# Keys and values of attention in rings of six chunk places, with half of the next head loaded in mid-head

## What was changed

Keys and values get six places of one chunk (1024 keys) each, used in a ring: chunk c of head h lies in place (4h + c) mod 6. Chunks 0 and 1 of the next head are loaded during blocks 5 to 8 of a head, in quarter pieces, one after every second transpose: keys in blocks 5 and 6, values in blocks 7 and 8. Chunks 2 and 3 are loaded at the head's change as before, behind the last use of chunks 0 and 1 of the old head. Bias and q have two buffers instead of three and are loaded one group ahead in the first block of a group. The row buffers between VectorE and ScalarE are seven instead of eight.

```diff
--- before.py
+++ after.py
@@ -18,7 +18,9 @@
 QB = 2 * P
 TPQ = QB // P
 NBQ = T // QB
-RINGS = 3
+RINGS = 2
+SLOTS = 6
+PARTS_EARLY = 4
 JT = T // P
 BINS = 8
 THRESHOLDS = [-1.5, -1.0, -0.5, 0.0, 0.5, 1.0, 1.5]
@@ -71,9 +73,20 @@
 
 
 
-def load_k_chunk(sp, k_dram, k_sb, h, c, loaded):
-    keys = slice(c * CH, (c + 1) * CH)
-    sp.dma_start(k_sb[:, :, keys], k_dram[h, :, :, keys]).then_inc(loaded, 16)
+def slot_of(h, c):
+
+    return (h * CPT + c) % SLOTS
+
+
+def arrived(h, c):
+
+    return 16 * (1 + (PARTS_EARLY if c < SLOTS - CPT else 1) * h)
+
+
+def load_k_chunk(sp, k_dram, k_sb, h, c, loaded, part=0, parts=1):
+    wide = CH // parts
+    at, first = slot_of(h, c) * CH + part * wide, c * CH + part * wide
+    sp.dma_start(k_sb[:, :, at:at + wide], k_dram[h, :, :, first:first + wide]).then_inc(loaded, 16)
 
 
 def load_q(sp, q_dram, q_sb, group, loaded):
@@ -645,12 +658,13 @@
            k_sb, q_sb, lw, lh, k_loaded, q_loaded, bias_loaded):
     NBLK = HEADS * NBQ
     GROUPS = HEADS * NB
-    LAP = 3 * B // QB
+    LAP = RINGS * B // QB
     STEPS = TPQ * CPT
     JPC = CH // P
     PER_GROUP = B // QB
     BEHIND = CPT
     PAIRS = 3
+    ROWS = STEPS - 1
     EXP_LAG, LOW_LAG, WEIGH_LAG = 5, 6, 13
     TILES_PER_STEP = JT // STEPS
     COPY_STEP, TURN_STEP, ADD_STEP, SEE_STEP, SUM_STEP = 5, 5, 5, 7, 6
@@ -658,13 +672,14 @@
     TAIL_LAG = 8
     PAIRS_PER_BLOCK = STEPS // 2
     FIRST_LAG, FIRST_STEP = 3, 3
+    FIRST_EARLY = 5
 
     with ExitStack() as ctx:
         def sb(name, shape, dt=F32):
             return ctx.enter_context(nc.sbuf_tensor(name, shape, dt))
 
-        v_sb = sb("a_v", [P, JT * 2 * DH], F16)
-        rows = [sb(f"a_rows{i}", [P, CH]) for i in range(STEPS)]
+        v_sb = sb("a_v", [P, SLOTS * JPC * 2 * DH], F16)
+        rows = [sb(f"a_rows{i}", [P, CH]) for i in range(ROWS)]
         pos = {c: sb(f"a_pos{c}", [P, CH]) for c in range(CPT)}
         r_both = [sb(f"a_r{i}", [P, JPC, 2, P], F16) for i in range(CPT)]
         p_both = [[sb(f"a_p{i}{c}", [P, BY_DMA, 2, QB], F16) for c in range(CPT)] for i in range(2)]
@@ -720,8 +735,9 @@
 
             return like % PER_GROUP * TPQ + t
 
-        def v_half(j, s):
-            return v_sb[:, (2 * j + s) * DH:(2 * j + s + 1) * DH]
+        def v_half(h, j, s):
+            at = slot_of(h, j // JPC) * JPC + j % JPC
+            return v_sb[:, (2 * at + s) * DH:(2 * at + s + 1) * DH]
 
         def behind(n, like, s, lag):
 
@@ -747,9 +763,10 @@
                     h, b = divmod(group, NB)
                     return dram[b * B:(b + 1) * B, h * DH:(h + 1) * DH].rearrange("(k p) d -> p k d", p=P)
 
-                def load_v(h, c):
-                    own = slice(c * 2 * CH, (c + 1) * 2 * CH)
-                    sp.dma_start(v_sb[:, own], v_dram[h, :, own]).then_inc(v_loaded[c], 16)
+                def load_v(h, c, part=0, parts=1):
+                    wide = 2 * CH // parts
+                    at, first = slot_of(h, c) * 2 * CH + part * wide, c * 2 * CH + part * wide
+                    sp.dma_start(v_sb[:, at:at + wide], v_dram[h, :, first:first + wide]).then_inc(v_loaded[c], 16)
 
                 def load_bias(group):
                     load_bias_group(sp, rel_dram, lw[group % RINGS], lh[group % RINGS], group, bias_loaded[group % RINGS])
@@ -772,18 +789,32 @@
                                            r_both[c][:, 0:BY_DMA, :, :].rearrange("p j s k -> p (j s k)")) \
                       .then_inc(turned[c], 16)
 
+                def early(n, s):
+
+                    h, b = divmod(n, NBQ)
+                    if h + 1 < HEADS and FIRST_EARLY <= b < FIRST_EARLY + 4 and s % 2 == 1:
+                        c, part = divmod((b - FIRST_EARLY) % 2 * PARTS_EARLY + s // 2, PARTS_EARLY)
+                        if b < FIRST_EARLY + 2:
+                            if h and s == 1:
+                                sp.wait_ge(scored, h * NBQ * STEPS)
+                            load_k_chunk(sp, k_dram, k_sb, h + 1, c, k_loaded[c], part, PARTS_EARLY)
+                        else:
+                            if h and s == 1:
+                                sp.wait_ge(weighed, h * NBQ * STEPS)
+                            load_v(h + 1, c, part, PARTS_EARLY)
+
                 def next_k(n, c):
 
                     h, b = divmod(n, NBQ)
-                    if b == NBQ - 1 and h + 1 < HEADS:
-                        sp.wait_ge(scored, n * STEPS + (TPQ - 1) * CPT + c + 1)
+                    if b == NBQ - 1 and h + 1 < HEADS and c >= SLOTS - CPT:
+                        sp.wait_ge(scored, n * STEPS + (TPQ - 1) * CPT + c - (SLOTS - CPT) + 1)
                         load_k_chunk(sp, k_dram, k_sb, h + 1, c, k_loaded[c])
 
                 def next_v(n, c):
 
                     h, b = divmod(n, NBQ)
-                    if b == 0 and 0 < h < HEADS:
-                        sp.wait_ge(weighed, (n - 1) * STEPS + 2 * (c + 1))
+                    if b == 0 and 0 < h < HEADS and c >= SLOTS - CPT:
+                        sp.wait_ge(weighed, (n - 1) * STEPS + 2 * (c - (SLOTS - CPT) + 1))
                         load_v(h, c)
 
                 load_k_chunk(sp, k_dram, k_sb, 0, CPT - 1, k_loaded[CPT - 1])
@@ -793,27 +824,28 @@
                     load_v(0, c)
                 load_x(0)
                 for n in range(NBLK + 2):
-                    next_k(n, 0)
                     for s in range(STEPS):
+                        if s < CPT // 2:
+                            next_k(n, CPT // 2 + s)
                         if n < NBLK:
                             turn(n, s)
-                        if 0 <= s < CPT - 1:
-                            next_k(n, s + 1)
-                        if s % 2 == 1:
-                            next_v(n, s // 2)
+                            early(n, s)
+                        if s in (2, 4):
+                            next_v(n, CPT // 2 + s // 2 - 1)
                         last = n % PER_GROUP == PER_GROUP - 1
                         group = n // PER_GROUP
                         if s == 2 and last and group >= 1:
                             store_out(group - 1)
                             if group < GROUPS:
                                 load_x(group)
-                        if s == 3 and last and group + 2 < GROUPS:
+                        if s == 3 and not last and 1 <= group < GROUPS - 1:
                             sp.wait_ge(biased, group * PER_GROUP * STEPS + BEHIND)
-                            load_bias(group + 2)
-                        if s == 4 and last and group + 2 < GROUPS:
+                            load_bias(group + 1)
+                        if s == 4 and not last and 1 <= group < GROUPS - 1:
                             sp.wait_ge(scored, group * PER_GROUP * STEPS)
-                            ring = (group + 2) % RINGS
-                            load_q(sp, q_dram, q_sb[ring], group + 2, q_loaded[ring])
+                            ring = (group + 1) % RINGS
+                            load_q(sp, q_dram, q_sb[ring], group + 1, q_loaded[ring])
+
             @block.gpsimd
             def _(pool):
                 def position(n, like, s):
@@ -855,14 +887,15 @@
                     if s == 0 and like % PER_GROUP == 0:
                         pe.wait_ge(q_loaded[group % RINGS], 16 * (lap + 1))
                     if t == 0:
-                        pe.wait_ge(k_loaded[c], 16 * (n // NBQ + 1))
+                        pe.wait_ge(k_loaded[c], arrived(n // NBQ, c))
                     if like * STEPS + s >= PAIRS + CPT:
                         pe.wait_ge(lo_done, g + 1 - PAIRS - CPT)
                     elif like * STEPS + s >= PAIRS:
                         pe.wait_ge(biased, g + 1 - PAIRS + BEHIND)
                     q = slice(tile_of(like, t) * P, (tile_of(like, t) + 1) * P)
                     for half in range(CH // B):
-                        k = slice(c * CH + half * B, c * CH + (half + 1) * B)
+                        at = slot_of(n // NBQ, c) * CH + half * B
+                        k = slice(at, at + B)
                         out = score_of(like, s)[:, half * B:(half + 1) * B]
                         mm = split_product(pe, out, q_sb[group % RINGS][:, 0, q], q_sb[group % RINGS][:, 1, q],
                                            k_sb[:, 0, k], k_sb[:, 1, k], True, True)
@@ -873,7 +906,7 @@
                     if s == 0 and like >= 1:
                         pe.wait_ge(o_copied, n)
                     if s % 2 == 0:
-                        pe.wait_ge(v_loaded[c], 16 * (n // NBQ + 1))
+                        pe.wait_ge(v_loaded[c], arrived(n // NBQ, c))
                         pe.wait_ge(turned[c], 16 * TPQ * (n + 1))
                         pe.wait_ge(tail_copied, n * PAIRS_PER_BLOCK + CPT // 2 + c // 2 + 1)
                     for i in range(TILES_PER_STEP):
@@ -882,7 +915,7 @@
                             p_hi, p_lo = [p_both[like % 2][c][:, j % JPC, i, :] for i in range(2)]
                         else:
```

(8 more changed lines are left out.)

## The program it belongs to

```python
def _L0_conv_ref(fmap, w_qkv, rel_height, rel_width):
    qkv = jnp.einsum('oc,bchw->bohw', w_qkv, fmap)
    q, k, v = map(to_heads, jnp.split(qkv, 3, axis=1))      # 4 heads x 4096 x 128
    q = q * SCALE
    sim = jnp.einsum('bhid,bhjd->bhij', q, k)
    sim = sim + rel_pos_bias(q, rel_height, rel_width)      # lw + lh, each 64 wide
    attn = jax.nn.softmax(sim, axis=-1)
    out = jnp.einsum('bhij,bhjd->bhid', attn, v)
    return out.transpose(0, 1, 3, 2).reshape(b, HEADS * DH, H, W)

x = x + _L0_conv_ref(_ln_c(x), L0_conv_w_qkv, L0_conv_rel_height, L0_conv_rel_width)
t = _to_tokens(x)
t = t + _L0_ffn_ref(_ln_t(t), L0_ffn_W)                     # one of 8 weight matrices per token
x = _from_tokens(t, x)
```

## Baseline

| | us |
|---|---|
| median of 3 runs | 2032.41 |
| lowest, highest | 2032.03, 2035.68 |
| the profiled execution's own time | 2034.61 |
| its span in the trace | 2032.8 |

### Profiler output for the unedited kernel

One profiled execution on the slowest core, in us unless ns is written; L12 is line 12 of the kernel. 1 busy time (PEld: TensorE's weight loads), 2 busy tenths in 40 slices (PEclk: granted clock), 3 DMA queues, 4 the chain that ended last, 5 costly groups with the idle time before them and its releaser, 6 DMA issues. The chain is left out here.

```text
span 2032.8 us, 36801 instructions
## 1 busy us (share of the span) xinstructions
PE 1888.8 (93%) x12710; PEld 1309.2 (64%) x12710; DVE 1628.7 (80%) x2807; ACT 1490.7 (73%) x2112; POOL 1123.7 (55%) x767
## 2 busy tenths in 40 slices
PE   4999999799999999999999899999989999996797
PEld 3777777366666666666666566666656666664454
DVE  5564564699989988999998889999988999996564
ACT  3333554599989887999998889999978999995111
POOL 3110221666666665666666666666656766660464
PEclk9999999899999999999999999999999999998799
DMA  6764796799999999999999999999999999997752
GB/s 210 224 202 141 248 320 208 182 179 193 179 188 188 186 217 206 178 190 185 186 184 211 210 186 189 190 188 186 196 216 183 193 185 188 197 180 139 269 166 89
DMA packets 1094966, 394.10 MB, mean 194 GB/s; under 512 B 980606, under 2 KB 1071230, under 8 KB 1093760
## 3 DMA queue, kind: packets, MB, share of 16 engines
q1 hardware_dynamic: 1080704, 347.65, 86.3%
q0 software_dynamic: 14080, 44.10, 6.7%
HBM read 89.62 MB, written 69.24 MB: 78 GB/s over the span
## 5 line engine op out<-in xcount | busy, mean ns | idle before, releaser
L825 POOL TENSOR_TENSOR a_pos<-bias_by_column,bias_by_row 128x1024 f32<-128x1024 f32 x512 | 973.1, 1901 | 521.4 <-DVE a_tops L996 457.0
L1012 DVE SCALAR_TENSOR_TENSOR a_r<-a_pair,a_r 128x1024 f16<-128x1024 f32 x512 | 624.7, 1220 | 95.3 <-ACT a_r L954 87.5
L996 DVE CUSTOM_DVE_ANT_0 a_rows<-a_pair,a_pos 128x1024 f32<-128x1024 f32 x512 | 625.2, 1221 | 50.8 <-PE a_pair L70 33.3
L944 ACT ACTIVATE a_pair<-a_rows,a_neg_top,scales 128x1024 f32<-128x1024 f32 x512 | 619.4, 1210 | 46.1 <-DVE a_tops L996 45.5
L954 ACT ACTIVATE a_r<-a_pair 128x1024 f16<-128x1024 f32 x512 | 522.7, 1021 | 49.2 <-issue 21.6
L68 PE MATMUL a_o<-a_p,a_v 128*128 128x256 f16 x1792 | 489.9, 273 | 37.1 <-DMA a_p<-a_r 37.1
L70 PE MATMUL a_o<-a_p,a_v 128*128 128x256 f16 x1792 | 490.1, 274 | 0.0
L69 PE MATMUL a_o<-a_p,a_v 128*128 128x256 f16 x1792 | 490.0, 273 | 0.0
L68 PE MATMUL a_pair<-k,q 128*128 128x512 f16 x1024 | 391.2, 382 | 27.4 <-DVE a_r L1012 11.0
L69 PE MATMUL a_pair<-k,q 128*128 128x512 f16 x1024 | 391.0, 382 | 0.0
L70 PE MATMUL a_pair<-k,q 128*128 128x512 f16 x1024 | 390.6, 381 | 0.0
(11 more groups left out here) (172 smaller groups left out, 2376.2 us busy)
## 6 DMA issues: line engine op xcount, KB each, us to landing
p_w_raw<-w_bins POOLq DMA_DIRECT2D x64, 256.0 KB, 4.4
rel_products<-p_rel SPq DMA_DIRECT2D x32, 512.0 KB, 5.0
p_x<-x_t SPq DMA_DIRECT2D x8, 1024.0 KB, 6.9
q_halves<-p_out SPq DMA_DIRECT2D x32, 256.0 KB, 3.5
k_halves<-p_out SPq DMA_DIRECT2D x32, 256.0 KB, 2.7
v_halves<-p_out SPq DMA_DIRECT2D x32, 256.0 KB, 2.2
w_halves<-p_w_out POOLq DMA_DIRECT2D x32, 256.0 KB, 3.8
q<-q_halves SPq DMA_DIRECT2D x32, 256.0 KB, 3.9
```

Source lines behind the costliest of these rows:

```text
L825: pool.tensor_tensor(pos[c][:, :].rearrange("p (x y) -> p x y", y=SIDE), lw[own][:, k, :].unsqueeze(1).to_broadcast([P, CH // SIDE, SIDE]) ...
L944: act.activation(weights_of(like, s)[:, :], rows[s][:, :], ACT.Exp, bias=neg_top[:, t:t + 1], scale=scales[:, TRUE_LOGITS:TRUE_LOGITS + 1] ...
L996: dve.tensor_tensor_reduce(rows[s][:, :], score_of(like, s)[:, :], pos[c][:, :], 1.0, -3.0e38, ALU.add, ALU.max, tops[:, t, c:c + 1]) \
L1012: dve.scalar_tensor_tensor(out=r_both[c][:, :, 1, :], in0=weights_of(like, s)[:, :].rearrange("p (j k) -> p j k", k=P), scalar=2.0 ** P_UP ...
```

## On the chip

| | before | after |
|---|---|---|
| median of 4 runs, us | 2032.48 | 2002.22 |
| lowest, highest | 2032.03, 2035.68 | 2001.49, 2005.32 |
| span of the profiled execution, us | 2032.8 | 2000.8 |

The account below looks back on a forecast made before the run. The prediction took TensorE to set the pace through attention. Keys -9, separated bias burst -3 and quarter pieces +4 summed to -8 us, or 2024; the likeliest case was put at 2023 us, range 1998 to 2031.

Parts of the forecast that it names:

- Waits for keys at a head's start: At head starts, TensorE's three waits of 3.0 us for key chunks should go: -9.3 us by windows, -8.1 to -9.0 by waits.
- The group's wait for transposed weights: In each two-block group, the bias burst stays ahead of the same transpose; most of 1.2 us stays, 30 groups give -3 us.
- all 37 us go: 1990: Case where the store's and input load's queue time fully feeds the group wait: all 37 us go, 1990 us; no chance given.
- Quarter pieces: Pieces of 0.6 us queue time beside the bias burst, in two blocks of each of three heads: +3.6 us.
- That seven row buffers suffice: Between VectorE and ScalarE, seven row buffers are enough because exponentials run five steps behind the bias; no size given.

## Looking back

### Why the prediction was wrong

The forecast was a gain of 9 us, to 2023 us; the kernel gained 30, to 2002. The direction was right, and two terms were mis-sized, with opposite signs: moving the bias and q loads was to give 3 us and gave 39.8, keys and quarter pieces together were to give 5.4 us and cost 9.1.

In this kernel attention is done in blocks of eight steps of about 2.9 us. One queue issues everything in order: in each step one transpose of softmax weights, and between the transposes all loads and stores. TensorE needs the transpose of step 4 (counted from 0) first, and every one of its waits for transposed weights, 31 before and 18 after, is for that one.

**The main cause is a backlog in that queue: output store, input load and the bias loads stood in one block ahead of the step-4 transpose, and moving the bias and q loads to the other block of the group removes most of it.** With bias and q loads moved from the second block of a group to the first, and nothing else of the change, the kernel took 1994.86 us against 2034.64 before on the same chip: 39.8 us, more than the whole change. TensorE's waits for transposed weights fell from 37.1 us to 5.5 us. The rest of the change, keys and values in rings with their quarter pieces, took 9.1 us of it back (2003.97 us). It was lateness of issue and not slower transfers: from the end of its issue to its landing the step-4 transpose took 2.5 us (median) in the loaded block before, and 2.5 to 2.7 us in the kernels in which the waits were nearly gone.

**Waits for keys at a head's start, forecast to go (-9 us): right as waits, but no gain is left in the kernel's time.** They fell from 8.1 to 0.4 us. With the rings kept and the bias and q loads put back beside the store, the kernel took 2034.14 us against 2035.28: the waits for keys had vanished and those for transposed weights had risen from 37.1 to 50.5 us. The gain is there in its place and lost in another: against the kernel with bias and q moved alone, TensorE is idle for 2.5 instead of 6.5 us in the 60 us around the second head's start, and for 6.8 instead of 1.5 us in the 260 us behind it, where the pieces are.

**The group's wait for transposed weights, forecast to stay but for 3 us: this step failed.** It was argued that the burst of four bias loads remains right ahead of the step-4 transpose, so that most of its wait stays, and that store and input load, one transpose earlier, add only an estimated 0.1 us per group. Moving the loads gave 39.8 us in place of these 3. The error was to take the time of store and load in the queue (about 1.5 us by the prediction's own rows) for something that the next transpose absorbs. In one group of the kernel before the input of the next transpose was ready 1.2 us before its issue started, and that issue took 2.96 us instead of the 1.53 us of one that finds the queue idle: the queue was already late. In the group that the prediction read, the transpose between the input load and the burst took 2.89 us as well. Lateness adds up. At the end of the step-4 transpose it was 6.2 us in the block with all the loads, and about 4.1 us in either block once they were split; TensorE waited at the first and hardly at the second. With the bias and q loads two steps later in their old block, behind the step-4 transpose, the kernel took 2001.48 us and the waits were 7.0 us. So neither the burst itself nor the sum of what one block's queue carries makes the wait, but what has piled up when the critical transpose is issued. The prediction named the case that store and load feed the wait fully, "all 37 us go: 1990", and gave it too little weight; the move alone landed close to it, at 1994.86 us.

**Quarter pieces, forecast at +3.6 us: too small.** They were priced at 0.6 us of queue time, once in each of six blocks that also load bias. A piece held the queue for 0.93 us (mean of 48; 30 of them took 0.95 to 1.3 us). In these blocks the step-4 transpose is 6.4 us behind again, as late as before the change. The queue of the kernel after in such a block, and TensorE behind it:

```profile
891.38 1.19 SPq L89 DMA_DIRECT2D k<-k_halves  x1
892.61 0.60 SPq L104 DMA_DIRECT2D bias_by_column<-rel_products  x1
...
895.29 1.59 SPq L788 DMA_TRANSPOSE a_p<-a_r  x1
...
899.62 0.27 PE L70 MATMUL a_o<-a_p,a_v 128*128 128x256 f16 x1 [0.95 <-DMA a_p<-a_r]
```

The piece is issued in 1.19 us, right ahead of the burst. Of the 18 waits left in the kernel after, 13, with 13.4 us of the 17.2, fall in or just behind blocks with pieces; 5.8 us of them are in the blocks with pieces that carry store and input load and no bias, for which the forecast had no term. Keys and pieces together were to bring 5.4 us; against the bias and q part alone they cost 9.1. With the pieces replaced by whole chunks, each issued behind the step-5 transpose, the waits were 7.3 us and the ratio to the kernel before 0.9804 (0.9769 to 0.9839), not to be told from that of the bias and q part alone (0.9808, 0.9794 to 0.9821); how much of that the number of issues did and how much their place was not separated.

**That seven row buffers suffice** was argued and not measured alone; the edit changes no wait and adds no instruction, only the choice of the buffer that is written and read. Two buffers of bias and q instead of three made GpSimd wait for bias (8.2 us in 6 waits, none with three), which cost no time that can be seen: ratios 0.9808 (0.9794 to 0.9821) with two and 0.9818 (0.9784 to 0.9852) with three.

**TensorE's clock was in no term of the forecast.** In the profiled runs the move of bias and q alone shortened the span by 39.9 us, from 2032.8 to 1992.9: TensorE's idle time fell by 28.7 us, and its busy time, for the same 12710 matmuls, by 11.2 us (1888.8 to 1877.6). Part of the latter is the clock. In the kernel before, TensorE had just been kept waiting for transposed weights for 3.35 us when its matmuls ran at half rate for a while, and the granted clock of that stretch was 0.50, that is 1.2 GHz instead of 2.4:

```profile
795.38 0.37 PE L68 MATMUL a_o<-a_p,a_v 128*128 128x256 f16 x1 [3.35 <-DMA a_p<-a_r]
795.54 0.42 PE L69 MATMUL a_o<-a_p,a_v 128*128 128x256 f16 x1
...
801.12 0.27 PE L70 MATMUL a_o<-a_p,a_v 128*128 128x256 f16 x1
...
794.20:800.80 6.60, 5.42 (x22) 3.05 (x23) 1.23 (x1) 2.24 (x3) 1.44 (x1) 0.50 1.15 202
```

The same happened around the end of the waits of 3.25 and 2.74 us, at 1169.34 and 1541.74 us. From 402 us to the end of attention the clock was at 1.2 GHz for 13.7 us in all, and for 3.4 us in the kernel with bias and q moved alone. With half of such time lost, that is an estimated 5 us of the gain.

**What stays open:** what makes up the other 6 us of busy time, and how the 28.7 us of idle time divide: TensorE's recorded waits for transposed weights fell by 31.6 us and those for keys by 2.2, while others, for VectorE above all (11.0 to 13.6 us), rose.

The Trainium skill's page "DMA: Bandwidth & Descriptors" (section "Issuing engines are not separate DMA queues") calls the time in which a sequencer starts a DMA "usually small relative to the DMA itself". Here a bias load takes 0.6 us to issue and lands about 2.7 us after the issue starts, and a transpose takes 1.5 to 3 us to issue and lands 4.6 us after its start. By these rows the issue is no small part, and in a queue that issues a transpose every 2.9 us it is what ran out.

### What to carry to other kernels

Where one queue issues everything in order, measure how late each critical transfer is against the end of what makes its input, not how long the transfer ahead of it took; a step that looks filled with waiting may already be late. Spread loads so that none of it has piled up when the transfer that is needed first is issued: behind it, or in another block. Splitting a load into pieces multiplies issues, and where the queue is the scarce thing that can cost more than the stall it removes.

### What the runs showed of the hardware

- The issue of a DMA transpose took 1.53 us (median) with the queue idle before it, 2.05 us right behind another transpose, and 2.9 us right behind a store and a load of 256 KB each, with its input ready in every case (kernel before).
- A load's own issue hardly depended on its size: 0.6 us for a bias load of 64 KB, 0.58 us and up to 1.1 for a key chunk of 512 KB, 0.57 to 0.7 us for 18 of the quarter chunks of the kernel after and 0.95 to 1.3 for the other 30. The size showed in the transpose behind it: 1.6 us behind the bias loads and 1.7 behind a quarter of a key chunk (128 KB), 2.7 behind a q load of 256 KB, 3.0 behind a key chunk of 512 KB (medians).
- After a burst the queue of the kernel before caught up only slowly: from 7.2 us behind at step 5 of the loaded block to 2.8 us at step 2 of the next, five steps later.
- The granted TensorE clock fell to 1.2 GHz around the end of each of the three longest waits for transposed weights in the kernel before (3.35, 3.25 and 2.74 us), for 6.8, 3.4 and 3.4 us.
